# Second ranking of a graph layer: ScalarE copies the places out of PSUM, VectorE merges them from SBUF behind the visits' one-hots

## The chip, the cores and the metric

One core of a Trainium2 chip runs one program. The metric is the device time of one execution in microseconds; a time for the kernel is the median of several executions. The engines are TensorE (PE, with its weight loads PEld), VectorE (DVE), ScalarE (ACT), GpSimd (POOL) and SyncE (SP).

## What is computed

A gated graph layer over 6250 nodes and 100000 edges, followed by a mixture of six experts of which each node takes two:

```python
xl = x @ W.T + b
msgs = xl[src]
agg = segment_sum(msgs, dst, num_segments=6250)
cnt = segment_sum(ones, dst, num_segments=6250)
mean = agg / max(cnt, 1)
...
input_in  = conv(hidden, W_in,  b_in,  src, dst)
input_out = conv(hidden, W_out, b_out, dst, src)
x = x + gated_unit([input_in, input_out], hidden)
x = x + experts(layernorm(x))
```

The two means go over the edges in both directions: in direction 0 edges belong to their destination, in direction 1 to their source. Only the order of the edges, not their values, is at stake in the change.

## The kernel before, in words

For each direction the edges are put in the order of the node that they belong to. The 50 groups of 128 nodes are called buckets (49 hold nodes). The edges lie as 128 partitions by 784 columns. **Ranking** gives each edge its place in the sorted list: count_keys counts the keys of each bucket, slot_bases makes the first place of each bucket, and place_keys runs over the 50 bucket numbers b. For each b, VectorE makes a one-hot of the bucket (128x784, L919), TensorE multiplies it with two triangular matrices into a pair of PSUM banks (L1619 and L1620, two halves of 392 columns; the pairs alternate with b), and VectorE merges that result into the tile `position` where the one-hot is set (copy_predicated, L969). slots_and_rows then splits `position` into slot and row and raises `ranked`. **Sorting** places 784 tiles of 128 edges by one-hot products (VectorE L994 and L997, ScalarE L614, TensorE L1639).

Direction 0 is ranked and sorted first. After that GpSimd gathers the rows of the nodes with one indirect transfer for each of 782 tiles (L440), into a ring of 16 tiles in direction 0 and of 32 in direction 1. TensorE sums the rows of a bucket: bucket_sum visits batches of four tiles from the bucket's first, `lo`, to its last, `hi` (`hi` of one bucket is `lo` of the next); each visit multiplies a one-hot of the nodes with the gathered rows (L1714) and with a column of ones (L1715), and every visit but the last of a bucket frees four slots of the ring (`slot_done`), for which the gathers wait. VectorE makes the visits' one-hots (L1093) after a key (L1084). The mean of bucket j - 1 is made in bucket j: VectorE L1113 to L1117, ScalarE's step hi_mean (L606), VectorE L1120, then ScalarE stores it by DMA (spill_mean, L637).

The second ranking, of direction 1, is woven by hand into the first eight buckets of the sums of direction 0 (rank_bucket on VectorE and on TensorE), and the second sorting into the other buckets (sort_bucket). On VectorE, rank_bucket(j) issues the key and the one-hot of the first visit, then `before`, the mean of bucket j - 1, the one-hots of the other visits, then `after`. On TensorE, rank_bucket(j) issues `before`, all visits but the last, `between`, and the last visit. In bucket 2 the first piece of places stands in `after` and in `between`; in buckets 3 to 7 two pieces each stand at these points. PLACE_CHUNKS cuts the 50 places into eleven pieces of four or five. VectorE makes the one-hot of place b + 4 ahead of the merge of place b; TensorE starts place b when the merge of b - 2 is done, since both use one pair of banks. ScalarE has only the means of the buckets in this stretch; after `ranked` it issues five DMAs with the weights of the experts (L658 to L661) and goes on to the columns of the sorting (L614). Behind the second ranking TensorE waits for the last merge, clears the sorting's banks and starts the sorting. The gathers of direction 1 follow those of direction 0 in one queue; the dense part and the experts follow the last gathers.

What the change touches: PLACE_CHUNKS; place_keys on VectorE and on TensorE; slot_bases, where the first one-hots are made; spill_mean's calls on ScalarE; the calls of rank_bucket.

Of the kernel before, what the change touches and what calls it, by code (L numbers as in the profile page):

```python
# [23 lines left out]
P = 128  # L24
# [3 lines left out]
NB = 50  # L28
NP = NB * P
NS = 784  # L30
HS = NS // 2
# [14 lines left out]
GROUP = 4  # L46
SETS = 4
SORT_BUFS = GROUP * SETS
COUNT_GROUPS = -(-NB // GROUP)
SORT_GROUPS = SORTED_TILES // GROUP  # L50
STEPS = NS + 4
# [17 lines left out]
FIRST_TURNS = 2  # L69
ROW_TURNS = 3  # L70
COUNT_CHUNKS = ((0, 4), (4, 7), (7, 10), (10, 13))
PLACE_CHUNKS = (0, 5, 10, 14, 19, 23, 28, 32, 37, 41, 46, 50)
SORT_BUCKET = 8
BURST = (3, 2)
TURN = 4
# [18 lines left out]
def gnn_moe_program(nc, x, edges, w, out, table, lists, means, routed):  # L94
    ctx = ExitStack()
    with ctx:
# [23 lines left out]
        def carve(user, shape, dt=F32, twin=False):  # L120

            words = 1
            for n in shape:
                words *= n
            words = words // 2 if dt == F16 else words
            words = -(-words // 8) * 8
            offset = region_at + 4 * at[user]
            at[user] += words
            assert at[user] <= REGION, (user, at[user])
            views = [nc.alloc_sbuf_tensor_at(f"{user}_{at[user]}{mark}", [P, *shape], dt_, offset=offset)[:]  # L130
                     for mark, dt_ in (("", dt), ("_low", F32R))[0:2 if twin else 1]]
            return views if twin else views[0]
# [5 lines left out]
        def twin_sb(name, shape):  # L138
# [27 lines left out]
        row_word = over(row_words_at, [SORT_BUFS, P])  # L166
        row_digit = row_word.bitcast(F16).rearrange("p s (m h) -> p s h m", h=2)
        onehot_at = SORT_BUFS // 2
        iota_half = carve("live", [STEPS], F16)
        position = carve("sort", [NS], F32)  # L170
        slot_of, row_of, pay_word = [[carve(user, [NS]) for user in ("sort", "live")] for _ in range(3)]
# [134 lines left out]

        names = ("consts const_step spread_ready edges_in ln_mean ln_stats rows_scaled h_ready hi_ready split_ready table_stored "
                 "dve_step onehot_ready onehot_used slots16_ready slot_prefix_ready base_ready "
                 "list_at_ready list_zeroed list_in  merged place_summed ranked sort_ready sort_used column_ready half_ready receivers_ready "
                 "decoded  turn owners_marked owners_summed rows_landed slot_done "  # L310
                 "node_onehot_used key_ready node_onehot_ready bucket_done inv_ready hi_mean_ready "
                 "inv_step evac_done fold_in fold_zero small_in fold_summed bias_folded fold_done experts_in x_used "
# [226 lines left out]
        def _(act):  # L539
# [93 lines left out]
            def spill_mean(j, k):  # L633
                hi_mean_step(j + 1, k)
                act.wait_ge(S["evac_done"], j + 3)
                act.sem_inc(S["turn"], 1)
                act.dma_start(means_tiles[bass.ds(j, 1), :, :].rearrange("a p d -> (a p) d"),  # L637
                              mean_a_t[:, k, :]).then_inc(spill_landed[k], 16)
# [13 lines left out]
                spill_mean(r * TURN + (SORT_BUCKET + n_ - 1), (n_ + 1) % 2)  # L652
                later_columns(r, ends[1], ends[2])

            for j in range(SORT_BUCKET - 1):
                spill_mean(j, j % 2)
            act.wait_ge(S["ranked"], 2)
            act.dma_start(r_w1, w["r_w1"].rearrange("(c p) n -> p c n", p=P)).then_inc(S["experts_in"], 16)  # L658
            act.dma_start(e_b3.rearrange("p e d -> p (e d)"), w["e_b3"].to_broadcast([P, NE * D])).then_inc(S["experts_in"], 16)
# [201 lines left out]
        def _(v):  # L861
# [77 lines left out]
            def slot_bases(d):  # L939
# [18 lines left out]
                e.tensor_single_scalar(s1[0:HALF], s0[0:HALF], 6, ALU.arith_shift_right)  # L958
                step(e.tensor_single_scalar(s1[HALF:P], s0[HALF:P], RADIX - 1, ALU.bitwise_and))
                e.tensor_copy(base_digits, s1).then_inc(S["base_ready"], 1)  # L960
                for b in range(GROUP):
                    onehot(b, b, iota_bucket)

            def place_keys(d, first, last):
                for b in range(first, last):
                    if b + GROUP < NB:
                        onehot(b + GROUP, (b + GROUP) % 8, iota_bucket)
                    v.wait_ge(S["place_summed"], d * NB + b + 1)
                    e.copy_predicated(two(position), two(slot_step[:, onehot_at + b % 8, 0:NS].bitcast(U16)),  # L969
                                      pairs[b % 2][:, :, 0:HS]).then_inc(S["merged"], 1)  # L970
                    v.wait_ge(S["merged"], d * NB + b + 3)

            def slots_and_rows(d):
# [183 lines left out]
            def place_chunk(n_):  # L1157
                place_keys(1, PLACE_CHUNKS[n_], PLACE_CHUNKS[n_ + 1])

            def last_count():  # L1160
                count_chunk(3)
                slot_counts(1)

            def last_place():
                place_chunk(10)
                slots_and_rows(1)
                e.memset(bias_pack.bitcast(F32), 0.0).then_inc(S["bias_clear"], 1)

# [1 line left out]
            rank_bucket(1, lambda: count_chunk(2), last_count)  # L1170
            rank_bucket(2, lambda: slot_bases(1), lambda: place_chunk(0))
            for j in range(3, SORT_BUCKET - 1):
                rank_bucket(j, lambda: place_chunk(2 * j - 5), lambda: place_chunk(2 * j - 4))
            rank_bucket(SORT_BUCKET - 1, lambda: place_chunk(9), last_place)
            for part in range(3):
                with v.Fori(part * TURNS // 3, (part + 1) * TURNS // 3) as r:
                    for n_ in range(TURN):
# [390 lines left out]
        def _(pe):  # L1568
# [43 lines left out]
            def place_keys(d, first, last):  # L1612
                for b in range(first, last):
                    pe.wait_ge(S["onehot_ready"], d * 2 * NB + NB + b + 1)
                    pe.wait_ge(S["merged"], d * NB + b + 1)
                    for h in range(2):
                        o = banks[2 * (b % 2) + h][:, 0:HS]
                        cols = slice(h * HS, h * HS + HS)
                        t.matmul(o, lower, slot_step[:, onehot_at + b % 8, cols], start=True, stop=False)  # L1619
                        ins = t.matmul(o, spread_row[:, b, :], base_digits[:, cols], start=False, stop=True)  # L1620
                    ins.then_inc(S["place_summed"], 1)
# [128 lines left out]
            rank_bucket(0, lambda: count_chunk(0), lambda: count_chunk(1))  # L1750
            rank_bucket(1, lambda: count_chunk(2), lambda: count_chunk(3))
            rank_bucket(2, lambda: slot_prefix(1), first_place)
            for j in range(3, SORT_BUCKET):
                rank_bucket(j, lambda: place_chunk(2 * j - 5), lambda: place_chunk(2 * j - 4))
            pe.wait_ge(S["merged"], 2 * NB + 2)
            clear_sort()
            for part in range(3):
                with pe.Fori(part * TURNS // 3, (part + 1) * TURNS // 3) as r:
# [281 lines left out]
```

## Time and profile before

| | |
|---|---|
| time, median of 3 runs (lowest, highest) | 3085.65 us (3080.97, 3090.76) |
| profiled execution: time, span | 3080.3 us, 3078.4 us |
| mean granted clock of TensorE, share of full | 0.918 |
| busy: PE, DVE, ACT, POOL | 2517.5, 1835.3, 1051.7, 2172.0 us |
| bytes read and written in HBM | 255.56 MB, 41.91 MB |
| the ranking of direction 1, from first place to last merge | 571 to 702 us |

Times in the trace are microseconds from the start of the span. A row of the lines view names line, engine, operation, output and inputs and the count; then the busy time, the mean of one in ns, and the idle time of the engine ahead of these instructions with what ended it. "issue" is idle time that ended without a wait that the trace shows. A row of the timeline has the start, the duration, and in brackets the idle time ahead of it with its releaser. POOL's durations are rough.

### The profile page before, as it was taken

The numbers are of one execution on the slowest core, as the hardware profiler recorded it, in microseconds if no ns is written. First come the engines' busy times: TensorE is split into PE (matmuls) and PEld (weight loads), VectorE is DVE, ScalarE is ACT, GpSimd is POOL, SyncE is SP. The second block draws the span as 40 slices with busy tenths as digits, with TensorE's granted clock in tenths as the row PEclk, the third lists the DMA queues.
The fourth block names the chain that finished last, engine by engine and source line by source line (L and its number), as shares of the span: only waits on it lengthen the run. The fifth ranks groups of instructions, "written<-read, shape, count | busy, mean of one in ns | idle before, by whom it ended". The sixth has DMA issues, their size and how long they took to land. (4 is left out here: it accounts for less than half of the span.)

```text
span 3078.4 us, 60616 instructions
## 1 busy us (share of the span) xinstructions
PE 2517.5 (82%) x14509; PEld 1551.9 (50%) x14510; DVE 1835.3 (60%) x5615; ACT 1051.7 (34%) x1744; POOL 2172.0 (71%) x2101
## 2 busy tenths in 40 slices
PE   5899994667888999898976888888878888499895
PEld 2455552223444444444534555555555555377774
DVE  8877775666656566656643666667656776622221
ACT  6377770003444444344411111212111221144443
POOL 0377777665777777777777777777777777267875
PEclk9999997778999999999977999999989999699998
DMA  5011102335333333333334444444444444135554
GB/s 169 9 35 44 43 18 59 91 92 153 100 103 101 105 101 103 97 104 102 102 105 122 129 125 128 128 130 130 125 127 122 130 129 128 43 65 79 80 79 53
DMA packets 176192, 298.88 MB, mean 97 GB/s; under 512 B 49731, under 2 KB 121412, under 8 KB 176070
## 3 DMA queue, kind: packets, MB, share of 16 engines
q0 software_dynamic: 104512, 234.02, 29.7%
q10 hardware_dynamic: 49718, 41.41, 4.2%
q1 hardware_dynamic: 21840, 22.20, 2.3%
q14 instruction: 91, 0.75, 0.1%
q8 instruction: 31, 0.51, 0.1%
HBM read 255.56 MB, written 41.91 MB: 97 GB/s over the span
## 5 line engine op out<-in xcount | busy, mean ns | idle before, releaser
L440 POOL DMA_INDIRECT ring<-split_rows,live x782 | 826.7, 1057 | 289.6 <-issue 233.1
L440 POOL DMA_INDIRECT over<-split_rows,gather_row x782 | 770.5, 985 | 238.1 <-issue 232.6
L1639 PE MATMUL bank<-over,over 128*128 128x393 f16 x5184 | 910.8, 336 | 14.0 <-DVE over L997 7.1
L1639 PEld LDWEIGHTS bank<-over,over 128*128 128x128 f16 x5184 | 509.4, 99 | 393.9 <-issue 31.9
L614 ACT ACTIVATE over<-live,live 128x788 f16<-128x788 f16 x392 | 342.8, 941 | 421.7 <-PE bank L1639 343.9
L401 POOL DMA_INDIRECT list<-sort,sort x272 | 282.9, 1040 | 204.7 <-DVE sort L978 114.8
L1714 PE MATMUL bank<-over,dense 128*128 x976 | 286.2, 396 | 152.7 <-SPq L528 78.4
L1714 PE MATMUL bank<-ring,dense 128*128 x976 | 293.7, 409 | 139.0 <-SPq L528 91.2
L1715 PE MATMUL bank<-ones_col,dense 128*128 128x1 f16 x1952 | 332.2, 170 | 0.0
L994 DVE TENSOR_SCALAR over<-iota_cols,live,live 128x128 f32<-128x128 f16 x784 | 245.1, 345 | 144.6 <-PE bank L1639 144.6
L1714 PEld LDWEIGHTS bank<-over,dense 128*128 x976 | 97.4, 100 | 313.2 <-issue 229.8
L606 ACT ACTIVATE hi_mean<-bank,inv_count 128x256 f32<-128x256 f32 x98 | 46.4, 473 | 609.2 <-DVE inv_count L1117 363.5
L614 ACT ACTIVATE over<-live,sort 128x788 f16<-128x788 f16 x256 | 226.3, 942 | 69.7 <-PE bank L1639 68.5
L1714 PEld LDWEIGHTS bank<-ring,dense 128*128 x976 | 100.3, 103 | 291.8 <-issue 205.3
L1962 PE MATMUL bank<-over,over 128*128 128x256 f32 x864 | 206.1, 403 | 29.8 <-issue 28.8
L468 POOL DMA_INDIRECT out<-over,dense x108 | 174.3, 1614 | 77.1 <-issue 52.4
L1778 PE MATMUL bank<-dense,dense 128*128 128x256 f32 (+1 forms) x588 | 226.6, 385 | 0.0
L1093 DVE TENSOR_TENSOR dense<-live,node_key 128x512 f32 x244 | 169.1, 694 | 89.2 <-DVE dense L1120 41.5
L994 DVE TENSOR_SCALAR over<-iota_cols,sort,sort 128x128 f32<-128x128 f16 x512 | 163.1, 342 | 83.4 <-PE bank L1639 82.6
L1779 PE MATMUL bank<-w_gate_low,dense 128*128 128x256 f32 (+1 forms) x588 | 211.2, 359 | 0.0
L1780 PE MATMUL bank<-dense,dense 128*128 128x256 f32 (+1 forms) x588 | 209.2, 356 | 0.0
L1962 PEld LDWEIGHTS bank<-over,over 128*128 128x128 f32 x864 | 174.4, 203 | 59.3 <-issue 33.1
(305 smaller groups left out, 3604.5 us busy)
## 6 DMA issues: line engine op xcount, KB each, us to landing
norm<-in_x SPq DMA_DIRECT2D x20, 640.0 KB
ring<-split_rows,live POOLq DMA_INDIRECT x782
over<-split_rows,gather_row POOLq DMA_INDIRECT x782, 2.7
split_rows<-over SPq DMA_DIRECT2D x10, 640.0 KB, 3.4
dense<-in_x ACTq DMA_DIRECT2D x50, 128.0 KB, 2.3
dense<-in_edge_means ACTq DMA_DIRECT2D x50, 128.0 KB, 2.7
out<-dense ACTq DMA_DIRECT2D x25, 256.0 KB
routed_rows<-dense ACTq DMA_DIRECT2D x25, 256.0 KB
```

The source lines that it names most:

```text
L401: g.indirect_dma_start(out=lists[0][:], out_offset=bass.IndirectOffsetOnAxis(ap=list_at[:, t_:t_ + 1], axis=0), in_=payload[:, 0, t_:t_ + ...
L440: g.indirect_dma_start(out=rings[d][:, i % ring_slots[d], :], out_offset=None, in_=table[:], in_offset=bass.IndirectOffsetOnAxis(ap=gather ...
L468: g.indirect_dma_start(out=out[:], out_offset=bass.IndirectOffsetOnAxis(ap=token[:, 2 * i + h:2 * i + h + 1], axis=0), in_=result[:, i % S ...
L614: a.activation(out_, iota_half, ACT.Sign, scale=-1.0, bias=slot_of[d][:, bass.ds(t, 1)]).then_inc(S["column_ready"], 1)
L994: ins = e.tensor_scalar(words, iota_cols[:, 0:P], row_of[d][:, bass.ds(t, 1)], pay_word[d][:, bass.ds(t, 1)], ALU.is_equal, ALU.mult)
L1639: ins = t.matmul(bank[h][:, 0:HS + 1], rows_(half), slots(h), start=False, stop=False, skip_group_check=True)
L1714: summed = t.matmul(sums[k][:, :], oh, rows, start=False, stop=False, skip_group_check=True)
L1715: ins = t.matmul(counts[k][:, 0:1], oh, ones_col[:], start=False, stop=False, skip_group_check=True)
L1778: t.matmul(o, a_hi, b_hi, start=first, stop=False, skip_group_check=True)
L1779: t.matmul(o, a_hi, b_lo, start=False, stop=False, skip_group_check=True)
L1780: return t.matmul(o, a_lo, b_hi, start=False, stop=last, skip_group_check=True)
L1962: ins = t.matmul(stream_bank[k][:, m * 2 * P:(m + 1) * 2 * P], w_stage[:, k, n_, c, m * P:m * P + P], right[:, k, c, :], start=(c == 0), s ...
```

## The change

The 50 places of the second ranking go in ten pieces of five. TensorE places a piece ahead of a bucket's visits and one ahead of its last visit, as before, but it waits for ScalarE's copy out of the pair of banks and no longer for VectorE's merge. ScalarE copies each result (128x784, f32) from PSUM into one of six buffers in SBUF, which lie over the parts of the sorting's buffers that are not in use there; before it overwrites a buffer it waits for the merge of six places before. ScalarE's copies stand in its program between the means of the buckets. VectorE merges from these buffers; in buckets 3 to 6 both pieces stand behind the one-hots of the visits, and bucket 7 has one piece. The one-hots run five ahead in place of four, in both rankings. The first ranking merges from PSUM as before.

```diff
--- before.py
+++ after.py
@@ -69,7 +69,9 @@
 FIRST_TURNS = 2
 ROW_TURNS = 3
 COUNT_CHUNKS = ((0, 4), (4, 7), (7, 10), (10, 13))
-PLACE_CHUNKS = (0, 5, 10, 14, 19, 23, 28, 32, 37, 41, 46, 50)
+PLACE_CHUNKS = tuple(range(0, 51, 5))
+AHEAD = 5
+COPIES = 6
 SORT_BUCKET = 8
 BURST = (3, 2)
 TURN = 4
@@ -166,6 +168,9 @@
         row_word = over(row_words_at, [SORT_BUFS, P])
         row_digit = row_word.bitcast(F16).rearrange("p s (m h) -> p s h m", h=2)
         onehot_at = SORT_BUFS // 2
+        place_copy = [over(region_at + 4 * (LIVE - sort_words) + 4 * k * NS if k < 4 else row_words_at + 4 * (k - 4) * NS,
+                           [2, HS]) for k in range(COPIES)]
+        assert 4 * NS <= onehot_at * STEPS // 2 and (COPIES - 4) * NS <= SORT_BUFS * P
         iota_half = carve("live", [STEPS], F16)
         position = carve("sort", [NS], F32)
         slot_of, row_of, pay_word = [[carve(user, [NS]) for user in ("sort", "live")] for _ in range(3)]
@@ -306,7 +311,7 @@
 
         names = ("consts const_step spread_ready edges_in ln_mean ln_stats rows_scaled h_ready hi_ready split_ready table_stored "
                  "dve_step onehot_ready onehot_used slots16_ready slot_prefix_ready base_ready "
-                 "list_at_ready list_zeroed list_in  merged place_summed ranked sort_ready sort_used column_ready half_ready receivers_ready "
+                 "list_at_ready list_zeroed list_in  merged place_summed place_copied ranked sort_ready sort_used column_ready half_ready receivers_ready "
                  "decoded  turn owners_marked owners_summed rows_landed slot_done "
                  "node_onehot_used key_ready node_onehot_ready bucket_done inv_ready hi_mean_ready "
                  "inv_step evac_done fold_in fold_zero small_in fold_summed bias_folded fold_done experts_in x_used "
@@ -652,8 +657,22 @@
                 spill_mean(r * TURN + (SORT_BUCKET + n_ - 1), (n_ + 1) % 2)
                 later_columns(r, ends[1], ends[2])
 
-            for j in range(SORT_BUCKET - 1):
-                spill_mean(j, j % 2)
+            def copy_places(n_):
+                for b in range(PLACE_CHUNKS[n_], PLACE_CHUNKS[n_ + 1]):
+                    act.wait_ge(S["place_summed"], NB + b + 1)
+                    if b >= COPIES:
+                        act.wait_ge(S["merged"], NB + 2 + b - COPIES + 1)
+                    a.copy(place_copy[b % COPIES], pairs[b % 2][:, :, 0:HS]).then_inc(S["place_copied"], 1)
+
+            spill_mean(0, 0)
+            spill_mean(1, 1)
+            copy_places(0)
+            for j in range(3, SORT_BUCKET - 1):
+                copy_places(2 * j - 5)
+                spill_mean(j - 1, (j - 1) % 2)
+                copy_places(2 * j - 4)
+            copy_places(9)
+            spill_mean(SORT_BUCKET - 2, SORT_BUCKET % 2)
             act.wait_ge(S["ranked"], 2)
             act.dma_start(r_w1, w["r_w1"].rearrange("(c p) n -> p c n", p=P)).then_inc(S["experts_in"], 16)
             act.dma_start(e_b3.rearrange("p e d -> p (e d)"), w["e_b3"].to_broadcast([P, NE * D])).then_inc(S["experts_in"], 16)
@@ -958,16 +977,21 @@
                 e.tensor_single_scalar(s1[0:HALF], s0[0:HALF], 6, ALU.arith_shift_right)
                 step(e.tensor_single_scalar(s1[HALF:P], s0[HALF:P], RADIX - 1, ALU.bitwise_and))
                 e.tensor_copy(base_digits, s1).then_inc(S["base_ready"], 1)
-                for b in range(GROUP):
+                for b in range(AHEAD):
                     onehot(b, b, iota_bucket)
 
             def place_keys(d, first, last):
                 for b in range(first, last):
-                    if b + GROUP < NB:
-                        onehot(b + GROUP, (b + GROUP) % 8, iota_bucket)
-                    v.wait_ge(S["place_summed"], d * NB + b + 1)
+                    if b + AHEAD < NB:
+                        onehot(b + AHEAD, (b + AHEAD) % 8, iota_bucket)
+                    if d == 0:
+                        v.wait_ge(S["place_summed"], b + 1)
+                        places = pairs[b % 2][:, :, 0:HS]
+                    else:
+                        v.wait_ge(S["place_copied"], b + 1)
+                        places = place_copy[b % COPIES]
                     e.copy_predicated(two(position), two(slot_step[:, onehot_at + b % 8, 0:NS].bitcast(U16)),
-                                      pairs[b % 2][:, :, 0:HS]).then_inc(S["merged"], 1)
+                                      places).then_inc(S["merged"], 1)
                     v.wait_ge(S["merged"], d * NB + b + 3)
 
             def slots_and_rows(d):
@@ -1161,8 +1185,12 @@
                 count_chunk(3)
                 slot_counts(1)
 
+            def two_places(n_):
+                place_chunk(n_)
+                place_chunk(n_ + 1)
+
             def last_place():
-                place_chunk(10)
+                place_chunk(9)
                 slots_and_rows(1)
                 e.memset(bias_pack.bitcast(F32), 0.0).then_inc(S["bias_clear"], 1)
 
@@ -1170,8 +1198,8 @@
             rank_bucket(1, lambda: count_chunk(2), last_count)
             rank_bucket(2, lambda: slot_bases(1), lambda: place_chunk(0))
             for j in range(3, SORT_BUCKET - 1):
-                rank_bucket(j, lambda: place_chunk(2 * j - 5), lambda: place_chunk(2 * j - 4))
-            rank_bucket(SORT_BUCKET - 1, lambda: place_chunk(9), last_place)
+                rank_bucket(j, lambda: None, lambda: two_places(2 * j - 5))
+            rank_bucket(SORT_BUCKET - 1, lambda: None, last_place)
             for part in range(3):
                 with v.Fori(part * TURNS // 3, (part + 1) * TURNS // 3) as r:
                     for n_ in range(TURN):
@@ -1612,7 +1640,10 @@
             def place_keys(d, first, last):
                 for b in range(first, last):
                     pe.wait_ge(S["onehot_ready"], d * 2 * NB + NB + b + 1)
-                    pe.wait_ge(S["merged"], d * NB + b + 1)
+                    if d == 0:
+                        pe.wait_ge(S["merged"], b + 1)
+                    elif b >= 2:
+                        pe.wait_ge(S["place_copied"], b - 1)
                     for h in range(2):
                         o = banks[2 * (b % 2) + h][:, 0:HS]
                         cols = slice(h * HS, h * HS + HS)
@@ -1750,9 +1781,10 @@
             rank_bucket(0, lambda: count_chunk(0), lambda: count_chunk(1))
             rank_bucket(1, lambda: count_chunk(2), lambda: count_chunk(3))
             rank_bucket(2, lambda: slot_prefix(1), first_place)
-            for j in range(3, SORT_BUCKET):
+            for j in range(3, SORT_BUCKET - 1):
                 rank_bucket(j, lambda: place_chunk(2 * j - 5), lambda: place_chunk(2 * j - 4))
-            pe.wait_ge(S["merged"], 2 * NB + 2)
+            rank_bucket(SORT_BUCKET - 1, lambda: place_chunk(9), None)
+            pe.wait_ge(S["place_copied"], NB)
             clear_sort()
             for part in range(3):
                 with pe.Fori(part * TURNS // 3, (part + 1) * TURNS // 3) as r:
```

## Rows read from the trace of the kernel before

**Rows 1.** The page's costliest groups: GpSimd's gathers of both directions.

```profile
L440 POOL DMA_INDIRECT ring<-split_rows,live x782 | 826.7, 1057 | 289.6 <-issue 233.1
L440 POOL DMA_INDIRECT over<-split_rows,gather_row x782 | 770.5, 985 | 238.1 <-issue 232.6
```

**Rows 2.** Stretches, GpSimd alone: stretch, length, busy (count), clock, DMA share, GB/s.

```profile
565.00:709.00 144.00, 92.73 (x94) 0.78 0.33 91
900.00:1100.00 200.00, 155.53 (x147) 0.97 0.36 103
1700.00:2500.00 800.00, 610.79 (x622) 0.94 0.44 127
```

**Rows 3.** Line L440: ns min/median/max, first and last start; idle until (us, times).

```profile
L440 POOL DMA_INDIRECT over<-split_rows,gather_row x782: 942/946/1411, 1611.5 to 2620.4; - x196
...
  PE bank L1714: 54.5, 35
```

**Rows 4.** GpSimd's waits, 565 to 710 us, then 720 to 740 (total, times, longest).

```profile
POOL ring L440 <- PE bank L1714: 24.5, 6, 7.3
...
POOL ring L440 <- PE bank L1714: 19.3, 1, 19.3
```

**Rows 5.** VectorE's timeline, 560 to 720 us.

```profile
571.93 1.03 DVE L969 COPY_PREDICATED sort<-over,bank 128x784 f32<-128x784 uint16 x1 [4.64 <-PE bank L1620]
...
577.67 1.02 DVE L969 COPY_PREDICATED sort<-over,bank 128x784 f32<-128x784 uint16 x1
...
611.83 1.03 DVE L969 COPY_PREDICATED sort<-over,bank 128x784 f32<-128x784 uint16 x1
...
615.48 2.94 DVE L1093 TENSOR_TENSOR dense<-live,node_key 128x512 f32 x4 [0.91 <-DVE dense L1120]
...
623.26 1.03 DVE L969 COPY_PREDICATED sort<-over,bank 128x784 f32<-128x784 uint16 x1 [4.51 <-PE bank L1620]
624.32 0.42 DVE L919 TENSOR_SCALAR over<-sort,iota_bucket 128x784 f16<-128x784 f16 x1
624.66 1.02 DVE L969 COPY_PREDICATED sort<-over,bank 128x784 f32<-128x784 uint16 x1
...
637.29 1.02 DVE L969 COPY_PREDICATED sort<-over,bank 128x784 f32<-128x784 uint16 x1
...
698.25 4.22 DVE L969 COPY_PREDICATED sort<-over,bank 128x784 f32<-128x784 uint16 x4 [4.95 <-PE bank L1620]
```

**Rows 6.** TensorE's timeline: the first placement behind that bucket's visits.

```profile
622.22 0.49 PE L1619 MATMUL bank<-over,sort 128*128 128x392 f16 x1
```

**Rows 7.** Lines, 530 to 720 us: VectorE's merges and a one-input operation.

```profile
L969 DVE COPY_PREDICATED sort<-over,bank 128x784 f32<-128x784 uint16 x50 | 51.1, 1022 | 24.1 <-PE bank L1620 24.0
...
L975 DVE TENSOR_SCALAR sort<-sort 128x784 int32<-128x784 int32 x1 | 0.6, 568 | 0.0
```

**Rows 8.** ScalarE's lines by form, whole run: a copy out of PSUM.

```profile
L600 ACT COPY w_gate<-bank 128x512 f32<-128x512 f32 x4 | 2.3, 570 | 0.0
```

**Rows 9.** VectorE's lines by form, whole run: two SBUF inputs of 784 elements.

```profile
L904 DVE SCALAR_TENSOR_TENSOR sort<-sort,sort 128x784 int32<-128x784 int32 x2 | 2.0, 976 | 0.1
```

**Rows 10.** GpSimd's timeline: gathers beside compares and merges, and behind the ranking.

```profile
616.28 1.46 POOL L440 DMA_INDIRECT ring<-split_rows,live  x1 [0.30 <-issue]
...
618.04 1.19 POOL L440 DMA_INDIRECT ring<-split_rows,live  x1 [0.30 <-issue]
...
623.29 0.95 POOL L440 DMA_INDIRECT ring<-split_rows,live  x1 [0.30 <-issue]
...
728.46 1.33 POOL L440 DMA_INDIRECT ring<-split_rows,live  x1 [19.33 <-PE bank L1714]
```

**Rows 11.** Line L919, the one-hots of the places: ns min/median/max.

```profile
L919 DVE TENSOR_SCALAR over<-sort,iota_bucket x100: 406/424/664, 40.6 to 686.4; 128x784 f16<-128x784 f16 x100
```

**Rows 12.** ScalarE's timeline behind the ranking.

```profile
706.80 9.23 ACTq L661 DMA_DIRECT2D dense<-in_e_w  x3
```

## The prediction

> **What bounds the kernel now.** I read the page's costliest groups first. The two largest are GpSimd's indirect gathers: 1564 of about 1 us, nearly every one followed by 0.3 us charged to its own issue [rows 1]. The cut into stretches shows what that means: in 900 to 1100 us the queue issues 147 gathers, one each 1.36 us, in 1700 to 2500 us 622, one each 1.29 us, and the busy time plus 0.30 us for each fills the stretch (155.5 + 44.1 of 200 us; 610.8 + 186.6 of 800 us) [rows 2]. So from the sorting on, the gather queue sets the pace. In the ranking, 565 to 709 us, it issues 94 in 144 us, one each 1.53 us [rows 2].
>
> The waits say why. Over the whole run the gathers wait 54.5 us for TensorE to release ring slots, the last of them issued at 2620.4 us [rows 3]; 24.5 us are six waits inside the ranking, 19.3 us the one behind it [rows 4]. These 43.8 us are the queue's only sizeable stalls for slots. The time to win lies in whatever makes TensorE's visits late there.
>
> That is VectorE's chain. In VectorE's timeline, take the bucket that begins at 612.86 us (611.83 + 1.03): mean and visits' one-hots until 618.42, one placement's one-hot, then a wait of 4.51 us for TensorE, four merges 1.40 us apart, key and first visit, five more placements, end at 638.31 [rows 5]. The wait exists because the first placement is queued on TensorE behind the bucket's visits: its matmul starts at 622.22 [rows 6], 3.8 us after VectorE has its compares out, and TensorE may hold only two placements in PSUM, so nothing is stored up. The lines view has 24.0 us of such waits in this stretch [rows 7], 4.64 of them ahead of the first chunk [rows 5] and 19.4 in the five buckets behind it. Those five periods run from 578.69 (577.67 + 1.02) to 702.47 (698.25 + 4.22): 123.8 us, 24.75 each [rows 5]. GpSimd needs about 16 gathers a bucket (782 for 49), at 0.95 + 0.30 some 20.2 us, so VectorE is the bound here.
>
> **The change part by part.**
> 1. Removed: VectorE's wait for TensorE in five buckets. The five placements of TensorE's piece ahead of a bucket are copied out of PSUM during VectorE's last merges, key, mean and compares, so when it comes to merge, five are in SBUF. The next five are placed while it merges these (7.0 us): TensorE is free 3.8 us behind the compares [rows 5, 6] and ScalarE has the first copied some 2.1 us later, at 5.9 us, ahead of the 7.0. Gain 19.4 us.
> 2. Moved: on VectorE the first piece of each bucket goes behind the visits. VectorE works in order and every instruction is the same, so the sum over 45 placements is unchanged: zero. A period becomes 24.75 - 3.9 + 1.4 (the tenth placement) = 22.3 us, four times, and the last has five placements.
> 3. Added, ScalarE: 50 copies of 784 columns. A copy of 512 columns out of PSUM took 570 ns [rows 8], in proportion 0.87 us, 1.0 us with the semaphore, below VectorE's 1.40. ScalarE sits idle there. The mean's step is now queued behind a piece of copies, which end about 1 us after VectorE's last merge, and is asked for some 4 us after it. Cost zero, except at the first merge of all, which waits for one copy that nothing hides: +0.9 us. Without this cover, each excess of a copy over 1.40 us would come 50 times.
> 4. Added, VectorE: one more one-hot ahead of the first piece, +0.34 us, the spacing from a one-hot's start to its merge's [rows 5]. The others are the same in number.
> 5. Changed, VectorE: the merge's data come from SBUF. The trace shows no such merge. A three-operand operation of 784 four-byte elements wholly in SBUF took 976 ns [rows 9]; the merge out of PSUM takes 1022 [rows 7]. Bounds: no gain, or 568 ns, which a one-input operation of 784 words took [rows 7], 50 x 0.45 = 23 us less. I take 976, the row with as many inputs: 50 x 0.046 = -2.3 us.
> 6. Added contention. The merge gets two SBUF inputs, as the visits' compare has. Gathers that met four compares back to back took 1.46 and 1.19 us, one beside a merge out of PSUM 0.95 [rows 10]. So GpSimd will lose time in the merges. A gather that slips in between two merges is held to their 1.40 us, 0.15 more than its 1.25; some 50 meet merges: 7 us on the queue, hidden by the 43.8 - 18 = 26 us of stalls that it keeps. The return blow falls on VectorE: a one-hot took 406 ns at the least, 424 in the median, 664 at the most [rows 11]. Bounds: 0, and 0.24 us on each of 45, +10.8 us. I take +2, near the median, as four compares took 2.94 us [rows 5], 0.74 each, where they held a gather up.
> 7. TensorE's last wait is for the copies instead of the merges; behind it comes the sorting, which needs VectorE anyway: zero. The weight loads that ScalarE issues behind the ranking, 9.23 us for three [rows 12], wait for VectorE's ranking before and after: they move along.
>
> Here a rule speaks against the change: the Trainium skill, SBUF — State Buffer, section Who interferes with whom, says that a VectorE instruction with two SBUF inputs contends with a GpSimd instruction that reads SBUF, and that the later of the two blocks fully until the first is done. Rows 10 agree in kind (1.46 us beside compares). By it, a gather that meets one merge loses up to that whole merge, and the sum would still stand while the queue's 26 us last.
>
> Sum for the end of the ranking: -19.4 + 0.9 + 0.3 - 2.3 + 2 = **-18.5 us**; bounds -20.5 and about -7 (no cheaper merge, every one-hot held).
>
> **Does it reach the end?** The queue's release at 728.46 [rows 10] comes 26.0 us after the last merge, through instructions that all wait for the ranking, so it moves by the whole amount. From there on the queue issues with 10.7 us of stalls in all (54.5 - 43.8) until its last gather, and what follows hangs on that. I take 18 us. The profiled execution took 3080.3 us, 1.9 over its span; the median of the runs is 3085.65, 5.35 more. 3085.65 - 18 = **3067.7 us** (3062.3 by the profiled one).
>
> **The rivals.**
> - A, the forecast: 0.78, range 3063 to 3074.
> - B, VectorE pays for the port: each one-hot is held by a gather. Price 10.8 us and no cheaper merge: 7 to 8 us are left, 3078. For it: the one-hot of 0.66 us. Against: the median of 0.42. 0.10.
> - C, slower: GpSimd is starved. Merges and one-hots now follow each other without a break for 14 us a bucket, about 68 us in all. If VectorE's next instruction always takes the memory ahead of the waiting gather, the queue stands for these 68 us; it has 43.8 to give, so it ends 24 us late: 3110. It decides at 43.8 us lost, some 35 of the 54 gathers that fall into merging. Against: behind back-to-back compares gathers got through with 0.5 us lost. 0.05.
> - D, the merge runs at two elements a step from SBUF: VectorE's placement falls to 0.95 us, then ScalarE's 1.0 paces it, 0.4 x 45 = 18 us more, within the queue's 26: 3050. Against: the 976 ns of two SBUF inputs. 0.04.
> - E, the change does not decouple: the second piece comes too late behind the visits and VectorE waits once a bucket, as long as before: 3085. It decides where TensorE is free later than about 5 us behind the compares; the rows say 3.8. 0.03.
>
> **How the numbers follow.** A difference of 0.3%, 9.3 us, is about what a measurement of this kernel can tell from none. A and D are faster by more; A loses a little to its bounds and gets a little of B: 0.80. Same: most of B, most of E and that part of A: 0.14. Slower: C and a little of E: 0.06. The range runs from 3057 (A's low end and the spread of runs, 10 us before) to 3081 (B and that spread); C, most of D and E stay out.
>
> **What would show it.** Right: merges end near 684 instead of 702 us; VectorE's wait ahead of merges is gone but for one of some 6 us ahead of the first, now for ScalarE; merges of about 0.98 us; 50 copies of 0.8 to 0.9 us; gathers in the ranking longer, 1.05 us or more in the mean, their waits for slots some 20 us, most of it the one behind the ranking; the last gather near 2602 us. Wrong: a wait for ScalarE ahead of the sixth merge in each bucket (E), merges or one-hots clearly longer (B), gathers of 2 us and no long wait behind the ranking (C), merges of 0.6 us (D). If the ranking ends 18 us earlier and the last gather does not, the argument on the way to the end is wrong.

## The result, and the profile after

The changed kernel took 3062.95 us in the median (3059.66 to 3067.27) beside 3086.32 us of the kernel before (four runs of each): a ratio of 0.9926, 95% interval 0.9906 to 0.9946. The profiled execution took 3059.66 us, its span 3057.9, which is 20.5 us less than the span of before. The ratio is worth 17 to 29 us.

VectorE's timeline of the changed kernel shows the first pieces, one bucket and the end of the ranking (start, duration, what ran, in brackets the idle time ahead and its releaser):

```profile
563.53 2.94 DVE L1117 TENSOR_TENSOR dense<-live,node_key 128x512 f32 x4 [0.90 <-DVE dense L1144]
566.38 0.42 DVE L938 TENSOR_SCALAR over<-sort,iota_bucket 128x784 f16<-128x784 f16 x1
572.29 1.03 DVE L993 COPY_PREDICATED sort<-over,over 128x784 f32<-128x784 uint16 x1 [5.49 <-ACT over L665]
...
577.93 1.03 DVE L993 COPY_PREDICATED sort<-over,over 128x784 f32<-128x784 uint16 x1
...
600.25 1.03 DVE L993 COPY_PREDICATED sort<-over,over 128x784 f32<-128x784 uint16 x1
602.68 0.29 DVE L1108 TENSOR_SCALAR node_key<-iota_cols,bucket_key 128x128 f32<-128x128 f16 x1 [1.40 <-issue]
603.57 0.69 DVE L1117 TENSOR_TENSOR dense<-live,node_key 128x512 f32 x1 [0.60 <-DVE node_key L1108]
604.17 0.15 DVE L1137 TENSOR_SCALAR has_edge<-bank 128x1 f32<-128x1 f32 x1
...
605.20 0.48 DVE L1144 SCALAR_TENSOR_TENSOR dense<-bank,inv_count,hi_mean 128x256 f32<-128x256 f32 x1 [0.62 <-ACT hi_mean L611]
606.60 2.94 DVE L1117 TENSOR_TENSOR dense<-live,node_key 128x512 f32 x4 [0.91 <-DVE dense L1144]
609.45 0.42 DVE L938 TENSOR_SCALAR over<-sort,iota_bucket 128x784 f16<-128x784 f16 x1
609.78 1.03 DVE L993 COPY_PREDICATED sort<-over,over 128x784 f32<-128x784 uint16 x1
...
616.81 1.04 DVE L993 COPY_PREDICATED sort<-over,over 128x784 f32<-128x784 uint16 x1
...
622.44 1.03 DVE L993 COPY_PREDICATED sort<-over,over 128x784 f32<-128x784 uint16 x1
...
676.40 5.32 DVE L993 COPY_PREDICATED sort<-over,over 128x784 f32<-128x784 uint16 x5
```

Set this beside [rows 5]. One wait is left ahead of a merge, the first, now for ScalarE's copy (L665). In the later buckets the merges follow the visits' compares (L1117) without a gap, ten of them 1.41 us apart (609.78 to 622.44, nine steps). The bucket from 601.28 to 623.47 took 22.2 us. The last merge ends at 681.72 instead of 702.47, 20.75 us earlier.

The lines view from 530 to 700 us (busy, mean ns of one, idle time ahead with its releasers):

```profile
L445 POOL DMA_INDIRECT ring<-split_rows,live x120 | 128.1, 1067 | 38.8 <-issue 35.3 <-PE bank L1745 3.4
L993 DVE COPY_PREDICATED sort<-over,over 128x784 f32<-128x784 uint16 x50 | 51.6, 1032 | 5.6 <-ACT over L665 5.5
L665 ACT COPY over<-bank 128x784 f32<-128x784 f32 x50 | 38.9, 813 | 57.4 <-PE bank L1651 56.9 <-DVE sort L993 0.5
L938 DVE TENSOR_SCALAR over<-sort,iota_bucket 128x784 f16<-128x784 f16 x50 | 20.9, 425 | 1.4
```

VectorE's 24.0 us of waits for TensorE [rows 7] are 5.5 us for ScalarE. A merge takes 1032 ns where it took 1022 [rows 7]: data in SBUF are not cheaper. ScalarE's copies wait for TensorE, hardly (0.5 us) for a buffer. GpSimd's line has 3.4 us of slot waits inside the ranking, where [rows 4] had 24.5.

ScalarE's timeline at the end of one bucket's first five copies, and at the start of its second five:

```profile
599.39 1.53 ACT L665 COPY over<-bank 128x784 f32<-128x784 f32 x2 [0.29 <-PE bank L1651]
601.27 0.81 ACT L665 COPY over<-bank 128x784 f32<-128x784 f32 x1 [0.35 <-PE bank L1651]
604.62 0.47 ACT L611 ACTIVATE hi_mean<-bank,inv_count 128x256 f32<-128x256 f32 x1 [2.54 <-DVE inv_count L1141]
...
613.55 1.53 ACT L665 COPY over<-bank 128x784 f32<-128x784 f32 x2 [8.45 <-PE bank L1651]
```

The step hi_mean stands behind the last copy, and ScalarE is idle for 2.54 us until VectorE has made what it needs: that is the margin under which the copies cost nothing. In the first of these five buckets it is 1.16 us.

The row at 613.55 shows why the sixth merge no longer waits. The sixth copy starts there, takes 0.81 us and is done at 614.4; the sixth merge starts at 616.81, 2.4 us later. In the other three buckets with ten merges 1.7 to 2.6 us are to spare.

GpSimd's timeline shows the gathers in a run of merges, and the release behind the ranking:

```profile
611.90 1.10 POOL L445 DMA_INDIRECT ring<-split_rows,live  x1 [0.30 <-issue]
...
614.71 1.10 POOL L445 DMA_INDIRECT ring<-split_rows,live  x1 [0.30 <-issue]
616.12 1.10 POOL L445 DMA_INDIRECT ring<-split_rows,live  x1 [0.30 <-issue]
...
677.61 1.67 POOL L445 DMA_INDIRECT ring<-split_rows,live  x1 [0.30 <-issue]
...
707.72 0.95 POOL L445 DMA_INDIRECT ring<-split_rows,live  x1 [11.42 <-PE bank L1745]
```

A gather beside the merges takes 1.10 us and starts every 1.40 us, VectorE's pitch; before, it took 0.95 [rows 10]. ScalarE's copies are not what lengthens it: the gather at 611.90 takes 1.10 us too, and ScalarE stands idle for the 8.45 us ahead of 613.55. The release comes at 707.72 instead of 728.46 [rows 10], 20.74 us earlier, and still 26.0 us after the last merge.

The source view of the gathers (first and last start; then what the queue waited for over the whole run, us and times):

```profile
L445 POOL DMA_INDIRECT over<-split_rows,gather_row x782: 942/946/1407, 1589.7 to 2599.1; - x196
...
  PE bank L1745: 24.3, 31
```

The last gather starts at 2599.1 instead of 2620.4 [rows 3]: 21.3 us earlier. From the release to it 1891.4 us pass (1891.9 before), from there to the span's end 458.8 (458.0 before). So what the ranking saved came through to the end in these two executions.

### The profile page after: what moved, and what is told of

It is laid out like the page before. It is cut to its first block and busy times, and to the rows that moved or that the text cites. A ratio compares the mean times of both kernels' runs of the same rounds, so it can differ in the third digit from the quotient of the medians.

```text
span 3057.9 us, 60711 instructions
## 1 busy us (share of the span) xinstructions
PE 2513.7 (82%) x14509; PEld 1552.1 (51%) x14510; DVE 1837.6 (60%) x5615; ACT 1090.3 (36%) x1794; POOL 2179.5 (71%) x2101
## 5 line engine op out<-in xcount | busy, mean ns | idle before, releaser
L1670 PE MATMUL bank<-over,over 128*128 128x393 f16 x5184 | 911.1, 336 | 11.2 <-ACT over L619 7.3
L1117 DVE TENSOR_TENSOR dense<-live,node_key 128x512 f32 x244 | 169.1, 694 | 88.2 <-DVE dense L1144 43.5
```

What stands on the lines that cost most here:

```text
L1670: ins = t.matmul(bank[h][:, 0:HS + 1], rows_(half), slots(h), start=False, stop=False, skip_group_check=True)
```

## The experiments

My theory: the gain is VectorE's wait once a bucket, and it takes both parts, the copies and the new order on VectorE. Whatever moves the end of the ranking moves the end of the kernel by as much. GpSimd is not starved by merges from SBUF, and ScalarE hides in its margin. All versions are edits of the changed kernel; a ratio is to the kernel before, run on the same chip.

**Old order on VectorE, copies and buffers kept.** Its pieces go back to where they were.

```diff
             def last_place():
-                place_chunk(9)
...
-                rank_bucket(j, lambda: None, lambda: two_places(2 * j - 5))
-            rank_bucket(SORT_BUCKET - 1, lambda: None, last_place)
+                rank_bucket(j, lambda: place_chunk(2 * j - 5), lambda: place_chunk(2 * j - 4))
+            rank_bucket(SORT_BUCKET - 1, lambda: place_chunk(9), last_place)
```

> ScalarE's copies and six buffers stay, but VectorE merges its two pieces where the kernel before had them: one ahead of the mean and the visits' one-hots, one behind. Theory (the gain is VectorE's wait behind the visits, and it takes both the buffers and the new order to hide it): the first piece of each bucket finds five places in SBUF, but the second still stands on TensorE behind the visits, so VectorE waits again, some 5 us in each of four buckets; the last merge falls near 702 us as before, and the time is that of the kernel before, 3080 to 3090 us. Rival (the buffers alone decouple VectorE from TensorE, the order adds nothing): no such waits, last merge near 682 us, 3060 to 3067 us.

Measured: 3083.02 us, ratio 0.9995 (0.9981 to 1.0008): no gain. Its lines view, 530 to 760 us:

```profile
L993 DVE COPY_PREDICATED sort<-over,over 128x784 f32<-128x784 uint16 x50 | 51.6, 1031 | 25.0 <-ACT over L665 24.9
```

VectorE's timeline of this kernel at the second piece of a bucket:

```profile
618.45 2.94 DVE L1117 TENSOR_TENSOR dense<-live,node_key 128x512 f32 x4 [0.91 <-DVE dense L1144]
621.30 0.42 DVE L938 TENSOR_SCALAR over<-sort,iota_bucket 128x784 f16<-128x784 f16 x1
626.67 1.04 DVE L993 COPY_PREDICATED sort<-over,over 128x784 f32<-128x784 uint16 x1 [4.94 <-ACT over L665]
```

The whole wait is back under another name: for the copy of a place that TensorE makes only behind the visits. Buffers alone bring nothing. The last merge ended at 696.21, 6 us ahead of what I had written, since in bucket 7 the last piece now stands ahead of the mean and the compares; what follows the ranking on VectorE began at 701.68, as before (702.5).

**New order, no copies.** VectorE merges from PSUM again, TensorE waits for the merges, ten pieces of five; the copies leave ScalarE's program (not shown).

```diff
-                    v.wait_ge(S["place_copied"], b + 1)
-                    places = place_copy[b % COPIES]
+                    v.wait_ge(S["place_summed"], d * NB + b + 1)
+                    places = pairs[b % 2][:, :, 0:HS]
...
-                        pe.wait_ge(S["place_copied"], b - 1)
+                    pe.wait_ge(S["merged"], d * NB + b + 1)
...
-            pe.wait_ge(S["place_copied"], NB)
+            pe.wait_ge(S["merged"], 2 * NB + 2)
```

> VectorE's new order and the ten pieces stay, but there are no copies: VectorE merges from PSUM, and TensorE holds two places at most, as in the kernel before. Theory: TensorE is held in the piece ahead of the visits until VectorE merges, so it visits late and places the second piece later still; VectorE waits 3 to 6 us in each of four buckets, and the ring is released about 10 us later in a bucket; last merge 700 to 710 us, 3083 to 3095 us. Rival (the order alone brings the gain): last merge near 682 us, 3060 to 3067 us. Whatever the time, gathers beside merges out of PSUM should take 0.95 us again, not 1.10.

Measured: 3084.02 us, ratio 1.0001 (0.9991 to 1.0012); the last merge ended at 705.66. VectorE's timeline of this kernel at the sixth merge of a bucket:

```profile
593.53 0.42 DVE L931 TENSOR_SCALAR over<-sort,iota_bucket 128x784 f16<-128x784 f16 x1
599.77 1.03 DVE L982 COPY_PREDICATED sort<-over,bank 128x784 f32<-128x784 uint16 x1 [5.82 <-PE bank L1637]
```

GpSimd's timeline of this kernel beside such merges:

```profile
602.15 0.95 POOL L445 DMA_INDIRECT ring<-split_rows,live  x1 [0.30 <-issue]
603.40 0.95 POOL L445 DMA_INDIRECT ring<-split_rows,live  x1 [0.30 <-issue]
```

The order alone brings nothing either: the wait, here 5.82 us, has moved ahead of the bucket's sixth merge, because nothing could be stored up. And the gathers beside merges out of PSUM take 0.95 us at a pitch of 1.25. VectorE's round of one-hot and merge is 1.40 us here as well, so the 1.10 and 1.40 of the changed kernel need the merge's data in SBUF. The next experiment shows that this alone is not enough.

**Each merge issued twice.** The second has the same data, so the result is unchanged; GpSimd has twice the merges to live with.

```diff
-                    e.copy_predicated(two(position), two(slot_step[:, onehot_at + b % 8, 0:NS].bitcast(U16)),
-                                      places).then_inc(S["merged"], 1)
+                    onehot_b = two(slot_step[:, onehot_at + b % 8, 0:NS].bitcast(U16))
+                    if d == 1:
+                        step(e.copy_predicated(two(position), onehot_b, places))
+                    e.copy_predicated(two(position), onehot_b, places).then_inc(S["merged"], 1)
```

> The changed kernel with every merge of the second ranking issued twice in a row (the same data into the same place). Theory (VectorE's chain sets the end of the ranking, and a shift of it reaches the end of the kernel one to one): 50 more merges of 1.03 to 1.06 us move the last merge by 52 to 54 us and the end by as much: 3113 to 3120 us. Rival (the gather queue has stalls to spare, so part of a shift is absorbed): the end moves by 35 us or less, 3098 or below. Second rival (GpSimd is starved once merges follow each other more densely): gathers of 2 us and more beside the merges and a time above 3125 us.

Measured: 3110.67 us, ratio 1.0082 (1.0065 to 1.0099), a span of 3109.0, 51.1 us over the changed kernel's. Its lines view, 530 to 760 us:

```profile
L445 POOL DMA_INDIRECT ring<-split_rows,live x122 | 124.9, 1023 | 94.0 <-PE bank L1747 59.3 <-issue 34.7
L996 DVE COPY_PREDICATED sort<-over,over 128x784 f32<-128x784 uint16 x50 | 51.8, 1035 | 1.7
L995 DVE COPY_PREDICATED sort<-over,over 128x784 f32<-128x784 uint16 x50 | 51.4, 1028 | 4.5 <-ACT over L665 4.4
```

GpSimd's timeline of this kernel in a run of doubled merges, and at the release behind the ranking:

```profile
604.11 0.95 POOL L445 DMA_INDIRECT ring<-split_rows,live  x1 [0.30 <-issue]
605.37 0.94 POOL L445 DMA_INDIRECT ring<-split_rows,live  x1 [0.30 <-issue]
...
763.10 1.31 POOL L445 DMA_INDIRECT ring<-split_rows,live  x1 [15.27 <-PE bank L1747]
```

The last merge ends at 737.23, 55.5 us later, and the release is 55.4 us later; 2.7 of the 55.5 are a later first one-hot (562.04 against 559.34). Gathers average 1023 ns, less than with single merges, none in the ranking takes over 1.69 us, and they wait 59.3 us for slots: they are held up by late visits, not starved.

The rows at 604.11 and 605.37 limit the reading of the gathers in the experiment before. VectorE merges out of SBUF nearly all this time, and yet a gather takes 0.95 us. A one-hot and two merges take 2.5 us here (one-hots start at 604.05 and 606.57), which is two gathers of 1.25. So a merge out of SBUF does not lengthen every gather beside it. The 1.10 us came with VectorE's round of 1.40 us, which is longer than a gather's 1.25; what in that round holds the gather is not shown. At the last gather (2650.7) 51.6 us of the shift are left; where the other 3.8 went stays open. The time is 2.3 us under the lower end that I had written.

**Each copy issued twice**, the second behind the first.

```diff
+                    a.copy(place_copy[b % COPIES], pairs[b % 2][:, :, 0:HS]).then_inc(S["copy_step"], 1)
+                    act.wait_ge(S["copy_step"], b + 1)
                     a.copy(place_copy[b % COPIES], pairs[b % 2][:, :, 0:HS]).then_inc(S["place_copied"], 1)
```

> The changed kernel with every copy of ScalarE issued twice, one behind the other, so that a place takes ScalarE about 1.9 to 2.0 us. Theory (the copies cost nothing while they run under VectorE's 1.40 us for a place, and each excess comes once for each place): 50 x 0.55 = some 27 us more, 3083 to 3095 us, with VectorE waiting for ScalarE ahead of merges or of the mean. Rival (ScalarE is so idle here that twice the copies are hidden too): 3060 to 3068 us.

Measured: 3071.11 us, ratio 0.9955 (0.9937 to 0.9972), a span of 3069.4, 11.5 us over the changed kernel's, where I had written some 27. ScalarE's timeline of this kernel:

```profile
571.27 0.82 ACT L665 COPY over<-bank 128x784 f32<-128x784 f32 x1
572.12 0.81 ACT L667 COPY over<-bank 128x784 f32<-128x784 f32 x1
572.83 0.82 ACT L665 COPY over<-bank 128x784 f32<-128x784 f32 x1
...
584.59 0.81 ACT L667 COPY over<-bank 128x784 f32<-128x784 f32 x1
585.30 0.48 ACT L611 ACTIVATE hi_mean<-bank,inv_count 128x256 f32<-128x256 f32 x1
```

VectorE's timeline of the same bucket:

```profile
581.84 0.16 DVE L1143 RECIPROCAL inv_count<-inv_count 128x1 f32<-128x1 f32 x1
585.89 0.48 DVE L1146 SCALAR_TENSOR_TENSOR dense<-bank,inv_count,hi_mean 128x256 f32<-128x256 f32 x1 [3.88 <-ACT hi_mean L611]
```

A place costs ScalarE 1.56 us here (571.27 to 572.83), not the 1.9 to 2.0 that I had written, for copies overlap: only 0.16 over VectorE's 1.40. And the cost does not come at the merges, of which only the first waited (6.2 us). It comes at the mean: hi_mean stands behind ten copies in ScalarE's program, so VectorE's step waits 3.88 us in place of 0.62. In the five buckets these waits are 14.3 us together, against 3.1 in the changed kernel: 11.2 us more, nearly all of the 11.5. Neither my number nor the rival's held. What covers the copies is the 2.54 us ahead of hi_mean that the changed kernel's row shows.

**TensorE's first piece ahead of bucket 2's visits**, against the one wait of 5.49 us that is left.

```diff
             def first_place():
+                slot_prefix(1)
                 pe.wait_ge(S["base_ready"], 2)
                 place_chunk(0)
...
-            rank_bucket(2, lambda: slot_prefix(1), first_place)
+            rank_bucket(2, first_place, None)
```

> The changed kernel with TensorE's very first piece of places moved ahead of all visits of bucket 2, so that VectorE's one remaining wait, 5.5 us ahead of the first merge, has its copies early. Theory (VectorE's chain sets the ranking's end): that wait goes, but the visits of bucket 2 and with them the next piece and ScalarE's copies come 5 to 8 us later, so that the mean of bucket 2 waits about 3 us for ScalarE; net 2 to 5 us less, 3057 to 3062 us. Rival (the late visits cost the gather queue more than the wait was worth): new stalls of the queue of 5 us in bucket 2 show at the end, 3063 us or more.

Measured: 3063.81 us, ratio 0.9943 (0.9930 to 0.9957); no gain over the changed kernel, and above the 3057 to 3062 us that I had written. The first merge starts at 564.52 instead of 572.29 (2.1 us of it because the first one-hot starts at 557.22 against 559.34), but VectorE gives it back at the next mean, as its timeline shows:

```profile
564.52 1.03 DVE L993 COPY_PREDICATED sort<-over,over 128x784 f32<-128x784 uint16 x1
...
577.58 0.16 DVE L1137 TENSOR_SCALAR has_edge<-bank 128x1 f32<-128x1 f32 x1 [3.44 <-PE bank L1758]
...
583.76 0.48 DVE L1144 SCALAR_TENSOR_TENSOR dense<-bank,inv_count,hi_mean 128x256 f32<-128x256 f32 x1 [5.75 <-ACT hi_mean L611]
```

3.44 us go to the visits, which are late now, 5.75 to hi_mean behind the copies. The ranking ends 2.3 us later than in the changed kernel (next step at 684.05 against 681.75). The stall that the rival named is there too, in bucket 2 on GpSimd's timeline:

```profile
568.20 0.94 POOL L445 DMA_INDIRECT ring<-split_rows,live  x1 [7.46 <-PE bank L1745]
```

The last gather is at 2605.0, 5.9 us later. How much of that is the stall and how much the later end of the ranking, this run does not separate.

**The experts' five weight loads on SyncE's queue**, one each in rounds 10 to 14 of its loop behind `ranked`, instead of ScalarE's, where they stand ahead of the sorting's columns.

```diff
+                    if n_ < len(cuts) - 2:
+                        sp.wait_ge(S["ranked"], 2)
+                        to, from_ = expert_loads[n_]
+                        sp.dma_start(to, from_).then_inc(S["experts_in"], 16)
...
-            act.dma_start(r_w1, w["r_w1"].rearrange("(c p) n -> p c n", p=P)).then_inc(S["experts_in"], 16)
...
```

> The changed kernel with the five weight loads of the experts taken from ScalarE's queue right behind the ranking (where their issue takes about 10 us ahead of the first columns of the sorting) to SyncE's queue, one each in five later buckets. Theory (the release of the ring behind the ranking hangs on VectorE's ranking and then on ScalarE's late columns, and the queue has 11.4 us of its stall left there): the release comes about 8 us earlier, the long stall falls to some 3 us, and the end moves by as much: 3053 to 3058 us. Rival (TensorE's own products of the first sorting groups hold the release, or the loads on SyncE delay the notes of landed rows by as much): 3061 us or more.

Measured: 3057.11 us, ratio 0.9912 (0.9899 to 0.9926). ScalarE's first columns start at 684.40 instead of 695.88, and GpSimd's stall behind the ranking falls from 11.42 us to 4.16. Its timeline:

```profile
700.35 1.48 POOL L445 DMA_INDIRECT ring<-split_rows,live  x1 [4.16 <-PE bank L1750]
```

The release is 7.4 us earlier than in the changed kernel (0.7 of it from a ranking that ends earlier), the last gather (2591.3) 7.8 us. Of that the span kept 2.5; behind the last gather it took 464.1 us in place of 458.8. In all the other traces that stretch is 457.0 to 460.1 us, also in the next one, which has the same edit; why it is longer here stays open. The time lies in the 3053 to 3058 us that I had written, but by time alone this version and the changed kernel are not told apart, as the intervals overlap. It is the fastest version that I ran.

**The last two together:**

> Both of these edits. Theory: the gains add until the queue's stalls inside and behind the ranking, 18 us in all, are used up; at most 11 us less than the changed kernel, 3051 to 3057 us, with the long stall behind the ranking gone or under 2 us. From there on gathers made longer by the merges out of SBUF (1.10 us) would count in full. Rival: no better than the better of the two alone.

Measured: 3063.59 us, ratio 0.9941 (0.9927 to 0.9955), no better than the first of the two and worse than the second, where I had written 3051 to 3057. GpSimd's timeline has its stall in bucket 2 now; the lines view, 530 to 760 us, shows that it is the only one:

```profile
570.33 0.95 POOL L445 DMA_INDIRECT ring<-split_rows,live  x1 [9.37 <-PE bank L1750]
L445 POOL DMA_INDIRECT ring<-split_rows,live x159 | 173.0, 1088 | 57.5 <-issue 48.2 <-PE bank L1750 9.4
```

Behind that stall the queue never waits for slots in this stretch, so it sets the pace itself, with gathers of 1088 ns: a shorter ranking has nothing more to give there.

## Why the prediction was right, and where its terms were off

**The bound and the mechanism** held. The wait lay between VectorE's order and TensorE's, and it needed both parts of the change: either alone gave the time of before. Rival E, that the change does not decouple, describes those two half versions; in the whole one there was no wait ahead of any sixth merge. In the bucket shown the first copy of the second five was out 4.8 us behind the compares (609.54 to 614.4) and wanted at 7.3, where 5.9 and 7.0 were said. TensorE's granted clock is no rival: it was 0.78 in the stage before [rows 2] and 0.79 in 565 to 688 us after.

**Parts 1 and 2.** The period was said to become 22.3 us, four times. From 578.96 (577.93 + 1.03) to the end of the last merge ahead of the last bucket's key, 668.24, four buckets took 89.28 us: 22.32 each. The last bucket's 13.5 us make it 102.8 where five took 123.8, 21.0 less. 19.4 of these are the removed wait. For the other 1.6 I can name pieces: one one-hot fewer behind the first piece (-0.34), three one-hots of 0.59 to 0.66 us in these buckets of before that are now 0.42 (-0.65 together), the mean now behind a compare, which it overlaps by 0.09, where it began 0.18 behind a merge (with the one-hots that changed place, some 0.16 a bucket, -0.8), and against them +0.45 for 45 slower merges: 1.3 of the 1.6. With +1.2 us at the first merge (part 3) and -0.1 in the first piece, the stage became 19.9 us shorter from its first one-hot to its last merge, where 18.5 was said. Another 0.8 us come from a first one-hot that starts earlier (559.34 against 560.16), ahead of all that the sum was about. That is chance: in the experiments' traces it starts between 557.22 and 562.04. So the 20.75 us at the last merge lie just outside the bounds of the sum, 7 to 20.5.

**Part 3**, at the first merge: it began 1.2 us later than before, counted from the stage's first one-hot: the 0.9 + 0.34 of parts 3 and 4. But the sentence that each excess of a copy over 1.40 us would come 50 times without ScalarE's cover is wrong about the place: with doubled copies the merges did not wait, the mean did, for hi_mean behind the copies.

**Part 4** counted the extra one-hot and not the one that is missing at the end: over the whole ranking the term is zero, not +0.34.

**Part 5** was mis-sized: -2.3 us said, +0.5 measured (50 x 0.010). The nearest row had as many inputs, but it was another operation.

**Part 6** was right for GpSimd: gathers held to 1.40 us. In 530 to 700 us 120 gathers took 1067 ns each, where they took 997 before (530 to 720 us): 8.4 us, 7 said. The stalls account for it: 43.8 of before, less 20.7 gained, less 8.4, leaves 14.7; the two views show 3.4 + 11.4. For VectorE it was mis-sized: +2 us said, but one-hots took 425 ns in the mean where all 50 of before took 441, -0.8 us. That speaks against rival B, which wanted each one-hot held, as the merges of 1032 ns do against rival D, which wanted 0.6 us. The three terms of parts 4 to 6 were said to make +0.04 us and made some -0.3 (0, +0.5 and -0.8). That the two sums are so close is luck: every one of the three was off, two of them by 2.8 us, and the errors cancelled.

Of the rule set against this change, the gather's 1.10 us show the kind of wait that the Trainium skill, SBUF — State Buffer, section Who interferes with whom, states. In size a gather lost 0.15 us to a merge of 1.03, up to 0.7 us (1.67 us in all) where five merges ran with no one-hot between, as much in one that came as compares gave way to merges, and nothing in the runs of doubled merges with one-hots between. Rival C needed 43.8 us of it; 8.4 came.

**The way to the end** held to within a microsecond in the two profiled executions: 20.75 us at the last merge, 20.74 at the release, 21.3 at the last gather, 20.5 in the span. I took 18 of 18.5; the whole 20.5 off the 3085.65 of the table would have given 3065.2. By the medians, 3086.32 to 3062.95, it is 23.4 us; the interval holds all three figures. The 3062.95 us lie on the lower end of A's 3063 to 3074. Doubled merges passed on 51.1 of 55.5 us, but with the loads on SyncE's queue the span kept only 2.5 of 7.8: one to one is not shown for every shift.

**Not shown.** With fewer than five buffers, ScalarE's hi_mean would stand behind a copy that waits for a merge behind the mean on VectorE, a circle; that is read from the program and was not tried.

## What to carry to other kernels

Where two engines wait for each other once a round because the results lie in the only pair of banks, buffers and order belong together: buffers let the producer run ahead, and the consumer must put its own work where the producer is late. Either alone brought nothing here. When an engine with idle time takes on the copies, look for what stands behind them in its program and how long it can wait: here 1.2 to 2.5 us at the mean, far less than the engine's idle time suggests. And check whether the gain is still paid at the end: here it passed through whole, as the gather queue had stalls to give.

## What I had not expected of the hardware

The merge was not cheaper with its data in SBUF (1032 ns against 1022 out of PSUM). While merges out of SBUF alternate with one-hots, GpSimd's gathers fall into VectorE's rhythm, 1.10 us each 1.40 us, and VectorE's one-hots are not lengthened (425 ns in the mean). With each merge doubled, the gathers are back at 0.95 us each 1.25. ScalarE's copies of 813 ns start some 0.72 us apart when one follows another (two in 1.53 us).
